# Attention scores as pairs of 64-row products, and the causal mask added on VectorE with the maximum

### Which function is being tuned?

```python
def _causal_sdpa(q, k, v):
    Tq = q.shape[2]
    scale = 1.0 / math.sqrt(q.shape[-1])
    scores = jnp.einsum('bhqd,bhkd->bhqk', q, k) * scale
    mask = jnp.tril(jnp.ones((Tq, Tq), dtype=bool))
    scores = jnp.where(mask, scores, -jnp.inf)
    probs = jax.nn.softmax(scores, axis=-1)
    return jnp.einsum('bhqk,bhkv->bhqv', probs, v)
...
A1 = _causal_sdpa(q1, k1, v)
A2 = _causal_sdpa(q2, k2, v)
diff = A1 - lam * A2
rms = jnp.sqrt(jnp.mean(diff * diff, axis=-1, keepdims=True) + EPS)
diff = diff / rms
diff = (1.0 - LAMBDA_INIT) * diff
...
x = x + _L0_attn_ref(xn, ...) + _L0_ffn_ref(xn, ...)
```

### What was edited?

The operands of the score products now hold one head of each pair in rows 0 to 47 and the other in rows 64 to 111, with no zero rows. Each product contracts over one head's rows alone (51 with the three maximum rows in pass B), and the products of two heads are issued one after the other, to two banks. Pieces of scores are packed into full banks, so a pass has five steps of two banks for the eleven steps of one bank before. The mask products are gone: VectorE adds a mask row from SBUF and reduces to the maximum in one instruction, one for each head and block of queries (sixteen a unit), that also writes the masked scores as bfloat16. Exponentials are all 512 wide (ten a unit). ORDER and the place of the row and maximum transposes in it are new, and the last two value products are exchanged.

```diff
@@ -66,7 +66,8 @@
     HG = NH // 4
     GROUPS = 6
     STACK = GROUPS * HD
-    MAX_AT = P - 3
+    ROWS = P // 2
+    MAX_AT = STACK
     NT = (2 * N) // P + NE - 1
     UNITS = B * HG * 2
     LAMBDA_INIT = 0.8 - 0.6 * math.exp(-0.3)
...
@@ -110,7 +111,10 @@
         late_experts = q_words // (KC * H)
         assert late_experts * KC * H == q_words
         q_at = (NE - late_experts) * KC * H
-        q_ring = big[:, q_at:q_at + q_words].bitcast(BF16).rearrange("p (r h n) -> p r h n", r=4, h=4)
+        q_ring = big[:, q_at:q_at + q_words // 2].bitcast(BF16).rearrange("p (r j n) -> p r j n", r=4, j=2)
+        after_q = big[:, q_at + q_words // 2:q_at + q_words].bitcast(BF16)
+        mask_row = after_q[:, 0:T]
+        masked_scores = after_q[:, T:4 * T].rearrange("p (k n) -> p k n", k=3)
         taken = [0]
         def in_big(n, dtype=F32):
...
@@ -183,19 +187,17 @@
         wproj_sb = sb("wproj_sb", [P, KC, D], F32)
         ident = sb("ident", [P, P], F32)
         identb = sb("identb", [P, P], BF16)
-        causal = sb("causal", [P, P], BF16)
         below = sb("below", [P, P], BF16)
         onesb = sb("onesb", [P, P], BF16)
         half = 4 * 2 * T // 2
-        pt_at = [4 * sum(T - P * j for j in range(kb)) for kb in range(KB + 1)]
-        shared = sb("shared", [P, max(NE * HC * D, half + pt_at[KB])], F32)
+        PT_BANKS = 10
+        shared = sb("shared", [P, max(NE * HC * D, half + PT_BANKS * T)], F32)
         w3_sb = shared[:, 0:NE * HC * D]
         k_ring = shared[:, 0:half].bitcast(BF16).rearrange("p (r j n) -> p r j n", r=4, j=2)
-        pt = [shared[:, half + pt_at[kb]:half + pt_at[kb + 1]].rearrange("p (h n) -> p h n", h=4)
-              for kb in range(KB)]
+        pt = shared[:, half:half + PT_BANKS * T].rearrange("p (m s n) -> p m s n", s=2, n=T)
         v_words = B * HG * KB * 4 * VW
         vbuf = sb("vbuf", [P, v_words + 2 * KB * 4 * 32], F32)
...
@@ -206,7 +208,7 @@
         assert NE * D // 2 <= v_words + 2 * KB * 4 * 32
         mx = sb("mx", [P, 2, 4, KB], F32)
         mrest = sb("mrest", [P, 2, 4, KB], F32)
-        mparts = sb("mparts", [P, 2, KB, 3, 4], BF16)
+        mparts = sb("mparts", [P, 2, KB, 2, 3, 2], BF16)
         mT = sb("mT", [12, 2, T], BF16)
         outT = sb("outT", [P, 2, T], F32)
         dT_b = sb("dT_b", [P, KC, T], F32)
...
@@ -322,33 +325,31 @@
         xv = x.rearrange("b (k p) d -> b p k d", p=P)
-        def groups_of(width):
-            gs = []
-            for t in range(KB):
-                heads = min(4, 512 // width(t))
-                gs += [(t, h, heads, width(t)) for h in range(0, 4, heads)]
-            return gs
-        A_GROUPS = groups_of(lambda t: P * (t + 1))
-        B_GROUPS = groups_of(lambda t: T - P * t)
-        NG = len(A_GROUPS)
-        assert len(B_GROUPS) == NG
-        ORDER = "AABABABmBABoBBAAVABVAABABVBV"
-        OUT_AT = 3
-        B_AHEAD = 3
+        A_SLOTS = (((1, 0, 0), (1, 1, 2 * P)), ((0, 0, 0), (2, 0, P)), ((0, 1, 0), (2, 1, P)),
+                   ((3, 0, 0),), ((3, 1, 0),))
+        B_SLOTS = (((0, 0, 0),), ((0, 1, 0),), ((1, 0, 0), (3, 0, 3 * P)), ((1, 1, 0), (3, 1, 3 * P)),
+                   ((2, 0, 0), (2, 1, 2 * P)))
+        NG = len(A_SLOTS)
+        assert len(B_SLOTS) == NG and 2 * NG == PT_BANKS
+        ORDER = "ABAVmoBABAVVBABV"
+        OUT_AT = 2
+        B_AHEAD = 2
         assert ORDER.count("A") == ORDER.count("B") == NG
         A_BANKS, B_BANKS = (bank[0], bank[1], bank[7]), (bank[2], bank[3], bank[5])
         V_BANKS = (bank[4], bank[6])
-        NS = NG + 1
+        NS = 2 * (NG + 1)
         O_AT = ORDER[:ORDER.index("o")].count("A")
         M_AT = ORDER[:ORDER.index("m")].count("B") + B_AHEAD
-        assert NS % 3 == 0 and 2 < O_AT < NG and 2 < M_AT < NG
+        assert NS % 3 == 0 and 0 < O_AT < NG and 0 < M_AT < NG
+        O_BANK, M_BANK = A_BANKS[2 * O_AT % 3], B_BANKS[2 * M_AT % 3]
+        V_ORDER = (0, 1, 3, 2)
+        V_SLOT = (1, 3, 3, 4)
+        PV_OF_SLOT = (1, 1, 3, 3, 4)
         EARLY = [range(f * NG // 4, (f + 1) * NG // 4) for f in range(4)]
...
@@ -358,8 +359,17 @@
         def b_place(g):
             return g if g < M_AT else g + 1
-        B_LAST = [max(n for n, g in enumerate(B_GROUPS) if g[0] == kb) for kb in range(KB)]
+        def pt_heads(kb):
+            if kb == 2:
+                return [(4, s, j * 2 * P) for s in range(2) for j in range(2)]
+            return [((0 if kb == 0 else 2) + j, s, 3 * P if kb == 3 else 0) for s in range(2) for j in range(2)]
+        def pt_diagonal(kb):
+            if kb == 2:
+                return pt[:, 4].rearrange("p s (j n) -> p (s j) n", j=2)[:, :, 0:P]
+            at = 3 * P if kb == 3 else 0
+            m = 0 if kb == 0 else 2
+            return pt[:, m:m + 2, :, at:at + P].rearrange("p m s n -> p (m s) n")
         def unit_loop(eng, body):
...
@@ -430,20 +440,23 @@
                 if not (isinstance(i, int) and 4 * i + r < 3):
                     sp.wait_ge(exp_done, NS * (4 * i + r - 2) + 3)
                 def heads(stack, s):
                     return row(stack[r % 2].rearrange("(g s j) d c n -> s g (d c) j n", s=2, j=2)[s],
                                2 * i + r // 2)
                 for s in range(2):
-                    rows = slice(STACK * s, STACK * (s + 1))
-                    sp.dma_start(q_ring[rows, r, 2 * s:2 * s + 2, :], heads(q_stack, s)
+                    rows = slice(ROWS * s, ROWS * s + STACK)
+                    sp.dma_start(q_ring[rows, r, :, :], heads(q_stack, s)
                                  ).then_inc(unit_in[r], 16)
                     sp.dma_start(k_ring[rows, r, :, :], heads(k_stack, s)).then_inc(unit_in[r], 16)
             def put_max(i, r):
-                sp.wait_ge(exp_done, NS * (4 * i + r) + M_AT + 1 + 3)
-                sp.dma_start(q_ring[MAX_AT:P, r, :, :], mT[:, r % 2, :]).then_inc(max_rows[r], 16)
+                sp.wait_ge(exp_done, NS * (4 * i + r) + 2 * M_AT + 2 + 3)
+                for s in range(2):
+                    sp.dma_start(q_ring[ROWS * s + MAX_AT:ROWS * s + MAX_AT + 3, r, :, :],
+                                 mT[6 * s:6 * s + 6, r % 2, :]).then_inc(max_rows[r], 16)
             n = 0
...
@@ -512,7 +524,7 @@
             own = Steps(pool, consts)
             own.done(pool.memset(ident[:, :], 0.0))
             own.done(pool.memset(identb[:, :], 0.0))
-            own.done(pool.memset(causal[:, :], 0.0))
+            own.done(pool.memset(mask_row[:, :], 0.0))
             own.done(pool.memset(below[:, :], 1.0))
             own.done(pool.memset(onesb[:, :], 1.0))
             own.done(pool.memset(minus1[0:3, :], -1.0))
...
@@ -522,7 +534,8 @@
                 own.done(pool.affine_select(out=m[:, :], in_=m[:, :], compare_op=ALU.not_equal, fill=1.0,
                                             base=0, pattern=[[-1, P]], channel_multiplier=1))
-            own.done(pool.affine_select(out=causal[:, :], in_=causal[:, :], compare_op=ALU.is_ge, fill=NEG,
+            last = mask_row[:, T - P:T]
+            own.done(pool.affine_select(out=last, in_=last, compare_op=ALU.is_ge, fill=NEG,
                                         base=0, pattern=[[-1, P]], channel_multiplier=1))
             own.done(pool.affine_select(out=below[:, :], in_=below[:, :], compare_op=ALU.is_gt, fill=0.0,
...
@@ -616,13 +628,13 @@
             def step(i, r, tail):
                 if r == 0:
                     pr.before, pr.n = STEPS_OF_4 * i, 0
-                for kb in range(KB):
-                    if kb == r % 2:
+                for v in range(KB):
+                    if v == r % 2:
                         scatter_slots(i, r)
-                    pool.wait_ge(exp_done, NS * (4 * i + r + 1) + b_place(B_LAST[kb]) + 1 + 3)
+                    pool.wait_ge(exp_done, NS * (4 * i + r + 1) + 2 * b_place(V_SLOT[v]) + 2 + 3)
                     pool.sem_inc(pool_on, 1)
-                    diag = pt[kb][:, :, 0:P]
+                    diag = pt_diagonal(V_ORDER[v])
                     pool.affine_select(out=diag, in_=diag, compare_op=ALU.is_ge, fill=0.0, base=0,
                                        pattern=[[0, 4], [1, P]], channel_multiplier=-1).then_inc(masked, 1)
                 if r % 2 == 0:
...
@@ -790,20 +802,19 @@
             def step(i, r, tail):
                 last = tail and r == 3
-                for g, (kb, h0, heads, w) in enumerate(B_GROUPS):
-                    n = b_place(g)
-                    if n == M_AT + 1 and not last:
+                for g in range(NG):
+                    if b_place(g) == M_AT + 1 and not last:
                         copy_mT(i + (r + 1) // 4, (r + 1) % 4)
                     if g == OUT_AT:
                         load_weights(i, r)
                         copy_outT(i, r)
-                    act.wait_ge(st_ps, NS * (4 * i + r + 1) + n + 1)
-                    if g == 0 or B_GROUPS[g - 1][0] != kb:
-                        act.wait_ge(pv_done, KB * (4 * i + r) + kb + 1)
```

(173 more changed lines are left out.)

### What did one profiled run look like?

How to read it: one execution, slowest core, us unless ns; L and a number is a source line. 1 busy time by engine, 2 the same in 40 slices (tenths; PEclk the granted TensorE clock), 3 DMA queues, 4 the chain that set the end, 5 groups by cost and what they waited for, 6 DMA issues and landing times.

```text
span 742.2 us, 18185 instructions
## 1 busy us (share of the span) xinstructions
PE 679.7 (92%) x5378; PEld 490.8 (66%) x5411; DVE 408.6 (55%) x874; ACT 348.3 (47%) x830; POOL 347.0 (47%) x554
## 2 busy tenths in 40 slices
PE   0999579999999999999986899999999999999991
PEld 0555345555555555555533799999999999999990
DVE  5676888888888888888847522332223322233210
ACT  0332257766666666666673142333333433334330
POOL 9343045555555555555566324344443444444421
PEclk9999889999999999999998999999999999999997
DMA  5469622313132313232117611212212122121124
GB/s 174 159 220 314 197 80 61 100 58 100 58 100 58 100 58 96 63 88 70 56 41 255 231 28 30 35 28 42 35 29 35 28 42 35 28 35 28 35 24 127
DMA packets 55997, 62.79 MB, mean 85 GB/s; under 512 B 7191, under 2 KB 48247, under 8 KB 55942
## 3 DMA queue, kind: packets, MB, share of 16 engines
q1 hardware_dynamic: 40662, 41.33, 17.5%
q0 software_dynamic: 8704, 10.37, 8.7%
q10 hardware_dynamic: 6608, 10.81, 4.7%
HBM read 39.84 MB, written 24.33 MB: 86 GB/s over the span
## 4 chain that ended last, share of the span: by engine, by line
PE 84%; DVE 7%; DMA 3%; issue 2%; ACT 2%; SPq 1%; POOL 0%; DVEq 0%; ACTq 0%; POOLq 0%
PE bank L1332 28%; PE bank L1224 11%; PE bank L1167 11%; PE bank L1355 10%; PE bank L1211 9%; PE bank L1169 4%; PE bank L1181 3%; PE bank L1234 2%; PE bank L1311 2%; PE bank L1243 1%; DVE mx L911 1%; PE bank L1325 1%; PE bank L1353 1%; DMA sums<-d_all,idx 1%; DVE big L882 1%
## 5 line engine op out<-in xcount | busy, mean ns | idle before, releaser
L911 DVE TENSOR_REDUCE mx<-bank 128x1 f32<-128x384 f32 (+3 forms) x352 | 207.7, 636 | 42.8 <-PE bank L1169 41.3
L805 ACT ACTIVATE shared<-bank 128x512 f32<-128x512 f32 (+1 forms) x352 | 180.2, 553 | 86.0 <-PE bank L1211 48.5
L840 ACT ACTIVATE d_all<-bank,b12T 128x128 f32<-128x128 f32 x312 | 89.1, 369 | 151.0 <-PE bank L1332 151.0
L1332 PE MATMUL bank<-d_all,x_all 128*128 128x128 f32 x1248 | 145.7, 275 | 0.1
L1332 PEld LDWEIGHTS bank<-d_all,x_all 128*128 128x128 f32 x1248 | 142.4, 192 | 0.4 <-ACT d_all L840 0.4
L1167 PE MATMUL bank<-shared,big 125*128 125x384 bf16 (+3 forms) x512 | 129.1, 303 | 9.9 <-DVE mx L911 8.1
L626 POOL TENSOR_SCALAR_AFFINE_SELECT shared<-shared 128x512 f32<-128x512 f32 x128 | 80.8, 639 | 93.7 <-ACT shared L805 92.7
L1111 DVE COPY d_all<-bank 128x256 f32<-128x256 f32 x39 | 16.6, 425 | 174.5 <-PE bank L1325 174.5
L1211 PE MATMUL bank<-big,shared 128*128 128x256 bf16 (+3 forms) x480 | 110.3, 297 | 1.4 <-ACT shared L805 0.9
L1169 PE MATMUL bank<-causal,identb 128*128 128x128 bf16 x512 | 98.7, 221 | 0.0
L1167 PEld LDWEIGHTS bank<-shared,big 125*128 125x128 bf16 x512 | 49.4, 98 | 70.3 <-DVE mx L911 60.5
(11 more groups left out here) (161 smaller groups left out, 683.7 us busy)
## 6 DMA issues: line engine op xcount, KB each, us to landing
big<-in_L_ffn_W ACTq DMA_DIRECT2D x16, 512.0 KB, 3.7
big<-q_stack SPq DMA_DIRECT2D x64, 96.0 KB, 2.2
shared<-k_stack SPq DMA_DIRECT2D x64, 96.0 KB, 2.2
shared<-in_L_ffn_W SPq DMA_DIRECT2D x8, 512.0 KB, 8.1
q_stack<-big SPq DMA_DIRECT2D x8, 384.0 KB, 3.1
k_stack<-big SPq DMA_DIRECT2D x8, 384.0 KB, 3.3
x_all<-in_L_attn_x SPq DMA_DIRECT2D x4, 512.0 KB, 9.1
q_stack<-big SPq DMA_DIRECT2D x8, 256.0 KB, 3.2
```

The source lines that it names most:

```text
L805: act.activation(pt[kb][:, h0:h0 + heads, :], src, ACT.Exp, scale=SCALE).then_inc(exp_done, 2 if last and n == M_AT - 1 else 1)
L840: ins = act.activation(hT[layer][:, q, c, :], bank[2 * layer + q][:, c * P:(c + 1) * P], ACT.Gelu, bias=b12T[:, bass.ds((layer * NE + e) * ...
L911: dve.tensor_reduce(mx[:, r % 2, h0:h0 + heads, t], src, X, ALU.max).then_inc(s_read, 2 if first and n == O_AT - 1 else 1)
L1332: mm = pe.matmul(o[:, c * P:(c + 1) * P], w[:, k * H + c * P:k * H + (c + 1) * P], rows[:, k, :], start=(k == 0), stop=(k == chunks - 1))
```

### What were the times without the change?

| | |
|---|---|
| median of 3 runs | 743.63 us (743.14 to 744.12) |
| span of the profiled execution | 742.2 us, 18185 instructions |
| TensorE products busy | 679.7 us, 92% |
| TensorE weight loads busy | 490.8 us, 66% |
| VectorE busy | 408.6 us, 55% |
| ScalarE busy | 348.3 us, 47% |
| GpSimd busy | 347.0 us, 47% |
| chain that ended last | PE 84%, DVE 7%, DMA 3% |

### What did the forecast say?

VectorE was to bound each attention unit: 8.2 us of work plus 0.8 us of semaphores and waits gives 9.0 us, 0.42 us less; times 32 about 13 us. Predicted 730 us, range 705 to 758 us.

### Did it help?

The kernel now needs 9.6% more time.

The changed kernel takes 815.89 us (median of 4 runs, 810.23 to 816.65) against 743.58 us before: a ratio of 1.0962, 95% interval 1.0942 to 1.0981. It is 72 us slower.

What follows compares the result with a forecast made beforehand.

Steps and rivals of the forecast that it cites:

- The step that failed: TensorE in an attention unit: without mask products and with both score passes halved, it would need about 6.3 us.
- two 64-row products run side by side: Score products on TensorE: pairs overlap, so each pass of about 2.2 us halves, 2.2 us in all.
- VectorE becomes the bound: Maxima in an attention unit: sixteen instructions in place of eleven add 0.4 us, so VectorE needs 8.2 us.
- the forecast's figures: Maxima on VectorE: 1.08 ns an element and, back to back, some 0.08 us for each instruction.
- waits and semaphores add 0.8 us: Attention unit: ten more semaphore increments, and waits for two of three banks, add 0.8 us, giving 9.0 us.
- The strongest way to the other side: VectorE's fused add and maximum costs 0.1 us more each: 10.2 us a unit, about 768 us; chance of slower 0.32.

Runs made afterwards that it cites:

- the pairs alone: The changed kernel with the mask back on TensorE (sixteen products of the identity a unit) and a plain maximum for each head and block: 810.28 us (1.0938).

### Why was the prediction wrong?

**The outcome and its main cause.** The kernel became 72 us slower, 743.6 to 815.9 us, because TensorE, relieved of work, was granted 1.2 GHz without a break from about 102 to 239 us and changed between both levels in the rest of the attention. A unit of attention takes 13.5 us at 1.2 GHz and 9.46 us at 2.4 GHz in the same run (9.42 us before). Over the first 29 units, counted from VectorE's first reciprocal of the sums of exponentials, the mean granted clock was 0.70 (from, to, length, then busy time and count of TensorE's products and weight loads, VectorE, ScalarE and GpSimd, and last the granted clock, the DMA share and GB/s, as in the rows below):

```profile
98.80:439.80 341.00, 270.18 (x2090) 92.48 (x2092) 243.20 (x1102) 188.07 (x348) 150.52 (x307) 0.70 0.21 62
```

They took 341.0 us, which is 66.7 us more than 29 times 9.46 us. That is the clock's share of the 72 us. Of the other 6 us, 1 us is what 29 units at 9.46 us cost over 9.42 us each, and 5 us lie in the last three.

That the clock is the cause and not a by-product was shown by adding work. With the score products of pass B (the transposed scores) issued twice, to no use, the granted clock was 1.00 from 100 to 400 us, all but the end of the units, and the kernel took 764.7 us, 51 us less than without; with those of pass A (the scores for the maxima) twice it took 774.4 us, with both 785.9 us. Waits of the new order or the new instruction of VectorE can't explain that, for both were still there.

In the changed kernel the low clock held although the waits of products were short. Waits of TensorE between 110 and 230 us, at 0.50 (us in total, times, longest us):

```profile
PE bank L1185 <- DVE mx L924: 10.7, 18, 0.6
PE bank L1231 <- ACT shared L816: 3.1, 9, 0.3
```

None is over 0.6 us. The Trainium skill, TensorE: Matmul & The Clock Gate, section "A second HAM failure mode: psum-queue depth-cycling", tells of a kernel whose TensorE idles briefly and often between groups of products, as they cycle through PSUM banks, and whose clock swings between its two levels. The trace agrees from about 239 us on, where the clock swings (0.50 from 281 to 289 us, 1.00 from 290 to 296 us); between 110 and 230 us it doesn't swing but stays low.

The step that failed: TensorE's new 6.3 us of work a unit were counted at the clock of before, so that VectorE was to become the bound. At 2.4 GHz TensorE is indeed busy for 6.53 us a unit, but at 1.2 GHz for 11.54 of 13.51 us, and there it stayed the bound: from 120 to 230 us at least 73% of the chain of waits lies on its products. The profile before had the warning: between 85 and 90 us and between 95 and 100 us, just ahead of the units, the clock already stood at 0.55 and 0.52, and it returned to 1.00 as the full units began. In the changed kernel it rose for some 3 us only (0.71 between 100 and 105 us) and then stayed at 0.50 until about 239 us.

Before, just ahead of the units, at their start, and in one unit:

```profile
95.00:100.00 5.00, 3.39 (x17) 2.15 (x18) 3.68 (x10) 3.41 (x7) 2.10 (x5) 0.52 0.35 107
100.00:105.00 5.00, 4.95 (x45) 1.97 (x44) 3.68 (x8) 2.42 (x5) 2.74 (x5) 1.00 0.11 28
250.78:260.20 9.42, 9.37 (x89) 4.97 (x89) 8.02 (x19) 6.62 (x14) 5.40 (x13) 1.00 0.32 99
```

After, at the start of the units, in one unit at the low clock and in one at the full clock:

```profile
100.00:105.00 5.00, 3.85 (x34) 1.12 (x34) 3.66 (x15) 2.54 (x6) 4.15 (x8) 0.71 0.29 80
192.30:205.81 13.51, 11.54 (x74) 3.63 (x75) 8.36 (x38) 6.61 (x12) 4.08 (x8) 0.50 0.21 69
300.09:309.55 9.46, 6.53 (x74) 2.41 (x72) 8.31 (x39) 6.39 (x12) 6.28 (x13) 1.00 0.35 98
```

**That two 64-row products run side by side** was right. Two products of 512 columns, one on each half of the rows, are over in the time of one: 0.39 us by the record, where a single one took 0.38 us before. The Trainium skill, TensorE: Matmul & The Clock Gate, "Part 3: Packing small matmuls — row/col tiling", states that products placed on different tiles of the array run at the same time. The trace agrees, by the same 0.39 and 0.38 us.

**That VectorE becomes the bound with about 8.2 us a unit** was right for its work, 8.31 us in the full-clock unit above, and right as to the bound only at that clock. The timeline after, at the full clock:

```profile
301.59 0.29 DVE L924 CUSTOM_DVE_ANT_0 big<-bank,big 128x128 bf16<-128x128 f32 x1 [0.64 <-PE bank L1185]
301.80 0.08 DVE L924 DVE_READ_ACCUMULATOR2_ANT mx<- 128x1 f32 x1
301.80 0.55 DVE L924 CUSTOM_DVE_ANT_0 big<-bank,big 128x384 bf16<-128x384 f32 x1
302.28 0.09 DVE L924 DVE_READ_ACCUMULATOR2_ANT mx<- 128x1 f32 x1
...
303.00 0.69 DVE L924 CUSTOM_DVE_ANT_0 big<-bank,big 128x512 bf16<-128x512 f32 x1
303.62 0.08 DVE L924 DVE_READ_ACCUMULATOR2_ANT mx<- 128x1 f32 x1
303.62 0.69 DVE L924 CUSTOM_DVE_ANT_0 big<-bank,big 128x512 bf16<-128x512 f32 x1
```

From start to start, 128, 384 and 512 elements take 0.21, 0.48 and 0.62 us, and 256 take 0.35 us. Four of each are 6.6 us, where the forecast's figures give 6.8 us.

**That waits and semaphores add 0.8 us** was somewhat too little. Of the 9.46 us VectorE is idle for 1.15 us, 0.64 us of it at the first maximum above, which waits for its scores. The unit was forecast at 9.0 us; at 9.46 us the gain would have been lost even at 2.4 GHz.

**The strongest way to the other side was the wrong one.** It was that the fused instruction costs 0.1 us more than a plain maximum. Its accumulator read of 83 ns starts together with the next instruction and adds nothing: 512 fused instructions kept VectorE busy for 222.5 us, and 512 plain maxima over the same pieces for 218.5 us, in the kernel with the pairs and with the mask back on TensorE. (Its sum isn't consistent either: 9.8 us of work and the forecast's 0.8 us of waits are 10.6 us, not 10.2 us.) Moving the mask alone, on the kernel before, cost 13.5 us (756.4 us) at a clock of 1.00. It makes sixteen instructions of eleven on VectorE, whose maxima then take 222.6 us where they took 207.7 us, 0.47 us more a unit; the forecast had 0.4 us for that.

**What stays open.** Which feature of the pattern the clock goes by isn't settled: with pass B doubled the clock held with TensorE busy for 39.3 us in 50, in the changed kernel it stayed low with 42.7 us in 50, and with the pairs alone it fell now and then with 40.9 us in 50. Why the changed kernel's later units alternate between both levels isn't settled either. No run held the clock without added work, so the 749 us that the changed kernel would take at 2.4 GHz throughout (815.9 less 66.7 us) are an estimate.

### What carries over to other kernels?

Taking work from a TensorE that is busy without a break can change its clock as well as its work: price the new unit at both clock levels and look, in the profile before, for stretches in which TensorE has gaps and see what clock they were granted. If a lighter TensorE comes out slower, look at the granted clock first; a run with useless products added on the side with slack tells whether the clock is the cause. And where the next engine stands at 83% of the bound, as VectorE did here (41.59 us in 50), relief of the first is worth little until that one is relieved as well.

### What did the runs show of the hardware that was not expected?

- The low clock lasted with TensorE hardly waiting: with no wait of a product above 0.6 us and 34.16 us busy in the 40 us from 120 to 160 us, TensorE stayed at 0.50 from about 102 to 239 us, some ten units, while units of the same program at the full clock had it busy for only 6.53 of 9.46 us.
- Useless work made the kernel faster by up to 51 us, and where it stood decided how much: the doubled products of pass B made a unit 0.4 to 0.6 us longer than the full-clock unit, those of pass A 0.7 to 0.9 us, and dead products ahead of pass A, twice as much work, 2.3 us, as much as the clock gave back.
- The fused add and maximum with an SBUF operand and a bfloat16 output takes the same 0.69 us for 512 elements as the plain maximum, and its accumulator read is hidden.
